# Second norm by adding a negated mean, two groups' products whole in fp32, and all four queues reordered

### What does this kernel compute?

```python
def wkv(k, v):                       # per batch and channel, over T
    e1, e2 = exp(pp - q), exp(u + k - q)
    y_t = (e1 * aa + e2 * v) / (e1 * bb + e2)
    ...                              # aa, bb decay by exp(-exp(time_decay)), add exp(k)*v, exp(k)

x = x + wkv(layernorm(x), ctx_v)
h = einsum('bsd,fd->bsf', layernorm(x), W1)
a = gelu(clip(round(h / 0.1), -32768, 32767) * 0.1)
x = x + einsum('bsf,df->bsd', a, W2)
```

### What was edited?

`WHOLE` goes from 1 to 2: the products of groups 0 and 1 are now in fp32. The second norm forms `-mean` on POOL and adds it where it subtracted the mean. And the calls of POOL, ACT, DVE and PE stand in another order (SyncE's is unchanged).

```diff
-    WHOLE = 1
+    WHOLE = 2
-        nmean = sb("nmean", [P, NB])
+        nmean = sb("nmean", [P, 2, NB])
...
-            def variance_of(k, g, st):
+            def moments_of(k, g, st):
                 b = batches(g)
                 PL.tensor_scalar(ve[:, k, b], st[:, b, 2], 1.0 / C, EPS, ALU.mult, ALU.add).then_inc(moments[k], 1)
-            def root_of(k, g):
-                b = batches(g)
+                PL.tensor_scalar(nmean[:, k, b], st[:, b, 1], -1.0, 1.0, ALU.mult, ALU.mult).then_inc(moments[k], 1)
+                pool.wait_ge(moments[k], 2 * (g + 1))
                 PL.tensor_tensor(root[:, k, b], ve[:, k, b], minus_half[:], ALU.pow).then_inc(rooted[k], 1)
...
             def roots2(g):
                 pool.wait_ge(stats2, g + 1)
-                variance_of(1, g, st2)
-                pool.wait_ge(moments[1], g + 1)
-                root_of(1, g)
+                moments_of(1, g, st2)
...
-                    last = PL.tensor_scalar(z[g % 2][:, i, :], xs[:, b, :], st2[:, b, 1:2], root[:, 1, b:b + 1],
-                                            ALU.subtract, ALU.mult)
+                    last = PL.tensor_scalar(z[g % 2][:, i, :], xs[:, b, :], nmean[:, 1, b:b + 1],
+                                            root[:, 1, b:b + 1], ALU.add, ALU.mult)
```

POOL's list, last half: `high_part(4)` to `high_part(7)` are gone, and `norm2(7)` comes before three more of the high parts:

```diff
             high_part(19)
+            roots2(7)
             high_part(20)
+            norm2(7)
             high_part(21)
             high_part(22)
             high_part(23)
-            roots2(7)
-            norm2(7)
             high_part(24)
```

DVE's list around the first `statistics2` (and `low_part(4)` to `low_part(7)` and `z_low(1)` are gone):

```diff
             scan(0, 1)
+            combine(0, 1)
             statistics1(4)
-            combine(0, 1)
             scan(1, 0)
+            products(0)
+            divide(0)
             combine(1, 0)
-            products(0)
+            add_attention(0)
+            statistics2(0)
             scan(1, 1)
-            divide(0)
+            statistics1(5)
+            combine(1, 1)
             scan(2, 0)
-            add_attention(0)
-            combine(1, 1)
-            statistics2(0)
+            statistics1(6)
             combine(2, 0)
```

PE's list near the last turn of z:

```diff
                 project(20, split=split)
+                turn_z(7)
+                project(21, split=split)
                 hidden(26, split=split)
-                project(21, split=split)
                 project(22, split=split)
-                turn_z(7)
+                hidden(27, split=split)
                 project(23, split=split)
-                hidden(27, split=split)
+                hidden(28, split=split)
                 project(24, split=split)
-                hidden(28, split=split)
```

More of the change, by code:

```diff
@@ L263, in norm1 @@
                 pool.wait_ge(stats1, g + 1)
[L264 to L267, removed]
+                moments_of(0, g, st1)
                 pool.wait_ge(rooted[0], g + 1)
-                PL.tensor_tensor(nmr1[:, b], nmean[:, b], root[:, 0, b], ALU.mult).then_inc(nmr1_ready, 1)
+                PL.tensor_tensor(nmr1[:, b], nmean[:, 0, b], root[:, 0, b], ALU.mult).then_inc(nmr1_ready, 1)
             def times_v(g):
@@ L306, in _ @@
             times_v(2)
+            norm1(4)
             times_v(3)
-            norm1(4)
             roots2(0)
@@ L312, in _ @@
             times_v(4)
+            times_v(5)
+            roots2(1)
+            norm2(1)
             norm1(6)
-            roots2(1)
-            times_v(5)
-            norm2(1)
             norm1(7)
@@ L320, in _ @@
             norm2(2)
-            high_part(4)
-            high_part(5)
             roots2(3)
-            high_part(6)
-            high_part(7)
+            times_v(7)
             norm2(3)
-            times_v(7)
+            high_part(8)
             roots2(4)
+            high_part(9)
             norm2(4)
-            high_part(8)
-            high_part(9)
             high_part(10)
             high_part(11)
+            roots2(5)
             high_part(12)
-            roots2(5)
+            norm2(5)
             high_part(13)
-            norm2(5)
+            roots2(6)
             high_part(14)
+            norm2(6)
             high_part(15)
             high_part(16)
-            roots2(6)
-            norm2(6)
             high_part(17)
@@ L442, in _ @@
             exp_k(1)
+            log_den(0, 0)
             exp_k(2)
-            log_den(0, 0)
+            reciprocal(0, 0)
+            log_den(0, 1)
+            weights(0)
+            reciprocal(0, 1)
+            weights(1)
             look_at_weights(0)
-            log_den(0, 1)
-            reciprocal(0, 0)
-            reciprocal(0, 1)
+            weights(2)
+            exp_k(3)
+            weights(3)
+            log_den(1, 0)
             look_at_weights(1)
[L450 to L457, removed]
             reciprocal(1, 0)
-            weights(3)
-            reciprocal(1, 1)
-            log_den(2, 0)
             weights(4)
-            copy_z(0)
-            reciprocal(2, 0)
             exp_k(4)
             weights(5)
+            log_den(1, 1)
+            copy_z(0)
+            reciprocal(1, 1)
+            weights(6)
+            look_at_weights(2)
+            weights(7)
+            quantise(0)
+            log_den(2, 0)
+            exp_k(5)
+            reciprocal(2, 0)
+            quantise(1)
             log_den(2, 1)
-            quantise(0)
-            weights(6)
             reciprocal(2, 1)
-            weights(7)
-            exp_k(5)
-            quantise(1)
             to_gelu()
@@ L480, in _ @@
             log_den(3, 0)
-            exp_k(6)
[L482 to L490, removed]
+            reciprocal(3, 0)
+            look_at_weights(3)
+            copy_z(1)
+            log_den(3, 1)
+            reciprocal(3, 1)
+            quantise(3)
+            log_den(4, 0)
+            exp_k(6)
             to_gelu()
@@ L493, in _ @@
             quantise(4)
+            gelu(4)
+            to_exp()
+            log_den(4, 1)
             quantise(5)
-            gelu(4)
-            gelu(5)
+            reciprocal(4, 0)
             quantise(6)
+            log_den(5, 0)
             copy_z(2)
[L499 to L502, removed]
+            reciprocal(4, 1)
             exp_k(7)
-            log_den(5, 0)
-            quantise(8)
             reciprocal(5, 0)
-            quantise(9)
             log_den(5, 1)
-            copy_z(3)
             reciprocal(5, 1)
             log_den(6, 0)
+            quantise(7)
             reciprocal(6, 0)
+            quantise(8)
+            to_gelu()
+            gelu(5)
+            gelu(6)
+            quantise(9)
+            copy_z(3)
+            gelu(7)
+            gelu(8)
             quantise(10)
+            gelu(9)
+            to_exp()
             log_den(6, 1)
+            reciprocal(6, 1)
             quantise(11)
-            reciprocal(6, 1)
             to_gelu()
-            gelu(8)
-            gelu(9)
+            gelu(10)
             quantise(12)
+            gelu(11)
             quantise(13)
-            gelu(10)
             copy_z(4)
-            gelu(11)
+            quantise(14)
             gelu(12)
-            quantise(14)
             gelu(13)
+            quantise(15)
             gelu(14)
[L529 to L538, removed]
             to_exp()
             log_den(7, 0)
+            quantise(16)
+            quantise(17)
+            log_den(7, 1)
+            copy_z(5)
+            reciprocal(7, 0)
+            quantise(18)
+            reciprocal(7, 1)
+            to_gelu()
+            gelu(15)
+            quantise(19)
+            gelu(16)
+            gelu(17)
+            gelu(18)
             quantise(20)
-            reciprocal(7, 0)
-            log_den(7, 1)
+            gelu(19)
+            gelu(20)
             quantise(21)
-            reciprocal(7, 1)
             copy_z(6)
-            to_gelu()
-            gelu(19)
             quantise(22)
-            gelu(20)
             quantise(23)
@@ L556, in _ @@
             quantise(25)
-            quantise(26)
+            copy_z(7)
             gelu(24)
             gelu(25)
-            copy_z(7)
+            quantise(26)
             quantise(27)
             gelu(26)
+            quantise(28)
             gelu(27)
-            quantise(28)
             gelu(28)
@@ L676, in _ @@
             statistics1(1)
+            statistics1(2)
             decay_rows()
-            statistics1(2)
             statistics1(3)
@@ L694, in _ @@
             combine(2, 0)
+            products(1)
             scan(2, 1)
-            statistics1(5)
+            divide(1)
             combine(2, 1)
             scan(3, 0)
-            products(1)
+            add_attention(1)
             combine(3, 0)
[L701 to L704, removed]
             products(2)
             statistics2(1)
+            scan(3, 1)
+            statistics1(7)
+            combine(3, 1)
             divide(2)
@@ L708, in _ @@
             scan(4, 0)
-            combine(3, 1)
-            statistics1(7)
+            add_attention(2)
```

(137 more changed lines are left out.)

### What did one profiled run look like?

The page is one execution under the profiler, slowest core; times in us unless marked ns, Lnnn a source line. Parts: engine busy times, 40 slices in busy tenths (PEclk is TensorE's granted clock), DMA queues, the critical chain, the costliest instruction groups (busy, mean ns, idle before and its releaser), DMA issues.

```text
span 115.7 us, 1982 instructions
## 1 busy us (share of the span) xinstructions
PE 88.8 (77%) x675; PEld 75.1 (65%) x675; DVE 91.0 (79%) x140; ACT 83.1 (72%) x155; POOL 78.8 (68%) x110
## 2 busy tenths in 40 slices
PE   0025672573999997899791899999999996799980
PEld 0013551453888896788590789888888884788850
DVE  0357799999989999999989925995999891574641
ACT  4233869893999999989989429766999935386700
POOL 4358840979945989958999803898990889747210
PEclk9999999999999999999999599999999999999998
DMA  3799999100000000000000020002002020041022
GB/s 81 249 330 362 365 387 347 56 0 0 3 6 0 3 3 0 0 0 6 0 0 0 0 91 0 6 0 91 0 6 91 5 89 0 0 139 48 0 96 96
DMA packets 7859, 8.54 MB, mean 74 GB/s; under 512 B 420, under 2 KB 7592, under 8 KB 7848
## 3 DMA queue, kind: packets, MB, share of 16 engines
q1 hardware_dynamic: 7840, 8.39, 21.8%
q10 hardware_dynamic: 8, 0.00, 0.0%
HBM read 6.29 MB, written 2.10 MB: 73 GB/s over the span
## 4 chain that ended last, share of the span: by engine, by line
PE 33%; DVE 22%; POOL 18%; issue 10%; DMA 8%; SPq 4%; POOLq 1%; ACT 1%
PE ps_h L868 15%; PE ps_o L893 14%; POOL z L289 9%; DMA xs<-in_x 8%; DVE state L617 7%; POOL act_hi L297 6%; DVE numden L626 3%; DVE st L579 3%; PE ps_z L843 2%; DVE quot L636 2%; DVE y_neg L644 2%; DVE xs L651 2%; SPq L214 2%; SPq L211 2%; PE ps_y L831 2%
## 5 line engine op out<-in xcount | busy, mean ns | idle before, releaser
L297 POOL TENSOR_SCALAR act_hi<-act 128x512 f16<-128x512 f32 x28 | 22.4, 799 | 14.5 <-ACT act L435 13.0
L868 PE MATMUL ps_h<-zT_hi,w1T 128*128 128x256 f16 x112 | 26.4, 276 | 0.7 <-DVE zT_lo L659 0.7
L893 PE MATMUL ps_o<-w2T,act_hi 128*128 128x256 bf16 x112 | 26.6, 275 | 0.1
L893 PE MATMUL ps_o<-w2T,act_lo 128*128 128x256 bf16 x112 | 26.6, 275 | 0.0
L868 PE MATMUL ps_h<-zT_lo,w1T 128*128 128x256 f16 x112 | 26.3, 276 | 0.0
L428 ACT ACTIVATE hq<-ps_h 128x512 int16<-128x512 f32 x32 | 18.9, 592 | 10.2 <-PE ps_h L868 9.9
L664 DVE SCALAR_TENSOR_TENSOR act_lo<-act,act_hi 128x512 f16<-128x512 f32 x28 | 19.9, 715 | 7.9 <-POOL act_hi L297 7.9
L289 POOL TENSOR_SCALAR z<-xs,st,root 128x256 f32<-128x256 f32 x16 | 22.7, 1426 | 0.7
L617 DVE TENSOR_TENSOR_SCAN state<-decay_row,ps_wkv 128x512 f32<-128x512 f32 x16 | 19.4, 1210 | 0.0
L435 ACT ACTIVATE act<-hq 128x512 f32<-128x512 int16 x32 | 19.2, 629 | 0.2
L579 DVE BATCH_NORM_STATS2 st<-xs 128x6 f32<-128x512 f32 x16 | 11.2, 698 | 7.4 <-DMA xs<-in_x 7.4
(11 more groups left out here) (61 smaller groups left out, 155.5 us busy)
## 6 DMA issues: line engine op xcount, KB each, us to landing
xs<-in_x SPq DMA_DIRECT2D x8, 256.0 KB, 7.5
ev_nat<-in_ctx SPq DMA_DIRECT2D x8, 256.0 KB, 6.6
w_nat<-in_L_ffn_W SPq DMA_DIRECT2D x2, 1024.0 KB, 8.8
out_dram<-xs SPq DMA_DIRECT2D x8, 256.0 KB, 2.1
par_rows<-in_L_xattn_time_decay ACTq DMA_DIRECT2D x1, 1.0 KB
par_rows<-in_L_xattn_time_first ACTq DMA_DIRECT2D x1, 1.0 KB
```

The source lines that it names most:

```text
L297: PL.tensor_scalar(act_hi[:, m % A_BUF, :], act[:, m % A_BUF, :], A_SCALE, 1.0, ALU.mult, ALU.mult).then_inc(hi_ready, 1)
L868: last = PE.matmul(ps_h[:, m % 2, j * GT:(j + 1) * GT], high_words(weights) if split else weights, part[g % 2][:, h * GT:(h + 1) * GT], st ...
L893: last = PE.matmul(ps_o[:, g % 2, i * C:(i + 1) * C], part[:, m % A_BUF, j * GT + i * T:j * GT + (i + 1) * T], weights, start=(f == 0 and ...
```

### How fast was the old version?

| what | value |
|---|---|
| median time of 3 runs | 117.81 us (116.53 to 119.49) |
| the profiled execution's own time | 117.51 us |
| its span | 115.7 us |
| busy PE / DVE / ACT / POOL | 88.8 / 91.0 / 83.1 / 78.8 us |
| chain that ended last, by engine | PE 33%, DVE 22%, POOL 18%, issue 10%, DMA 8% |
| POOL `nmean`, 128x2 | 193 ns each, x8 |
| one whole `project` step on PE, at 50.82 us | 1.89 us |
| one split `project` step on PE, at 67.51 us | 0.91 us |
| DVE `act_lo`, 128x512 | 715 ns each, x28 |

### What was expected?

No one engine bounds throughout: DVE up to about 60 us, then mostly PE. 7 us added, less 3 at the start, 4 middle, 3 to 4 end, 1 for z: 4 to 5 less, 113.5 us, range 110 to 117.5.

### Faster or slower?

Faster: a run takes 4.5% less time than it did.

The changed kernel takes 112.27 us (median of 4 runs, 111.55 to 112.78) against 117.93 us for the kernel before (4 runs): a ratio of 0.955, 95% interval 0.944 to 0.967, 5.7 us less. The ratio leaves out executions more than 1.5% above the fastest of the same kernel, so it can differ a little from the quotient of the medians. The profiled execution took 112.68 us, its span is 110.8 us.

A forecast was written before the change was run, and what follows sets the result against it.

The forecast's parts named there:

- 1 for the cheaper z at its chance: Second norm's z on POOL: 1 us less, counted for the chance that subtraction made z dear (POOL then gains up to 10).
- 3 at the start ... 3 to 4 at the end: New order: PE begins the network about 3 us earlier; the last z, no longer behind three high parts, saves 3 to 4.
- 3 more after 105: PE's idle time after 105 us, about 3 us, counted among the places where PE's added 7 us could go.
- Group 1 costs PE some 7 us: Group 1's eight hidden and project steps, whole instead of split, take PE about 0.85 us more each.
- 4 of the middle's waits: PE's idle time in the middle of the kernel takes up 4 us of the 7 us added.
- The way in which it would have ended slower: Group 1's fp32 steps meet DVE's saturated stretch, filling no middle idle time: about 121 us; chance of slower 0.10.

### Why the time came out as forecast though two of its terms did not

The main cause of the 5.7 us is the operation with which GpSimd forms z of the second norm. With only that changed (mean negated and added, old order, one whole group) the kernel took 110.8 us against 117.4, 6.6 us less; z's instruction fell from a median of 1227 ns to 558. With only that undone in the new kernel (same operands, `subtract` for `add`) z took 1224 ns instead of 560 and the kernel 114.9 us instead of 112.3. The new order gave 2.2 to 2.5 us, and the second whole group took 3.9 back once z was cheap. The 6.6 us are what the addition is worth by itself; beside a second whole group it is worth 2.3 to 2.6 us, no more than the order, because both the cheaper z and the whole group live on the same waits of TensorE: 23.5 us before, 17.8 with the addition alone, 16.0 with the whole group alone, 14.2 with both.

- The forecast was 113.5 us, range 110 to 117.5, with 4 to 5 us gained; 112.27 was measured. The direction and the sum were right. The sum was so by luck in part, because two errors of about the same size cancelled: the cheaper z was put some 5 us too low and the order some 4 us too high.
- **"1 for the cheaper z at its chance"** was the term that was mis-sized most. The prediction named the right mechanism, up to 10 us less for GpSimd if the subtraction was the reason, and then counted only 1 us, because no row told whether the operation or the scalars from memory made z dear. 11.8 us of GpSimd's time went, and the addition alone was worth 6.6 us of the whole. The rows that the prediction cited would have borne a larger weight: by their means z cost 5.6 ns a column and `act_hi` 1.6 (undisturbed, at 1.22 and 0.62 us, 4.8 and 1.2), and TensorE had waited 7.7 us for z. But which of the two it was took a run to tell.
- **"3 at the start ... 3 to 4 at the end"**, the two terms for the new order, came to 6 to 7 us, and the order was worth 2.2 to 2.5: 114.75 to 112.3 with the addition, 117.0 to 114.9 with the subtraction, both with two whole groups. TensorE did begin the network 3.3 us earlier, at 25.6 us instead of 28.9; 1.3 us of that belong to the cheaper z, as the addition alone in the old order began it at 27.6 us, and 2.0 to the order. The term for the end was the one that failed: there was less to take than it took. After 90 us TensorE of the kernel before waits once for longer than 0.1 us, the 1.6 us for the last z in the line below. The "3 more after 105" that the prediction counts as idle lies behind TensorE's last product (112.4 us, in a span of 115.7), and the changed kernel has the same 3.3 us there (107.5 of 110.8).

```profile
98.95 0.66 PE L843 MATMUL ps_z<-ident,z 128*128 128x128 f32 x4 [1.60 <-POOL z L289]
```

- **"Group 1 costs PE some 7 us"** was right: eight steps by the chain's pieces make 6.7 us. **"4 of the middle's waits"** as what hides them depends on what z costs, which the prediction did not say. With the dear z more was hidden than forecast: the second whole group alone changed nothing (117.0 against 117.6 us), its work filled TensorE's 5 us of gaps between 45 and 75 us, and over the span 7.4 us more of busy time met 7.5 us less of waits. With z cheap, 1.8 us of gaps were left between 30 and 90 us, the waits fell by only 3.6, and the group cost 3.9 us (110.8 to 114.75 in the old order), about 1 us more than the 3 that the forecast's 7 less 4 allow. The prediction added z's gain and the filling as independent terms, but a wait can be spent only once.
- The way in which it would have ended slower, fp32 steps that meet VectorE's saturated stretch and fill nothing, did not come. VectorE lost work with the same change (90.7 to 87.5 us busy in the old order with the addition): there it then idled 4 of 15 us between 45 and 60, where it had been full.

What stays open is whether the new order with one whole group, each list arranged for it, would beat 110.8 us. With the group split again and its parts put at the nearest places the new order took 123.7 us, with waits of 3.5, 3.4 and 4.5 us on TensorE for the low parts; that measures this placement and no more.

### What carries over to other kernels?

Two rows of one engine with the same kind of instruction and an unlike price for a column (here 4.8 and 1.2 ns) ask for a run that changes the operation alone; here the difference was the largest term of the sum. Idle time at the end of a span counts as a wait only if the engine still has work behind it. Idle time of an engine may be spent only once: if one part of a change shortens the waits and another is to be hidden in them, price the second against what the first leaves. And when several parts go into one change, measure the smallest alone, for here one edited operation did better in the old order than the full change.

### What did the runs show of the hardware that was not expected?

**Addition and subtraction have unlike prices on GpSimd.** `tensor_scalar` with two scalars for each partition over 128x256 fp32: 560 ns median as (add, mult), 1224 ns as (subtract, mult), with the same operands. With two columns, `ve` as (mult, add) and `nmean` as (mult, mult) both take 0.19 us at the median; no run here subtracts on so few columns.

**GpSimd's instructions last longer beside some of VectorE's.** In the kernel after, z's least is 552 and its most 1538 ns. The timeline at such a place (start us, us, instruction), first GpSimd, then VectorE:

```profile
52.61 2.08 POOL L283 TENSOR_SCALAR z<-xs,nmean,root 128x256 f32<-128x256 f32 x2
```

```profile
53.04 1.21 DVE L628 TENSOR_TENSOR quot<-numden,rden 128x1024 f32<-128x1024 f32 x1
```

Two z take 2.08 us where twice the median is 1.12; the 0.96 us over it falls in the time of VectorE's product of two fp32 operands. Two more pairs of z of this kernel are long, 1.61 us at 70.93 and 1.60 us at 86.82, and both run beside a VectorE `act_lo`, which reads two tensors in SBUF too (71.47 and 86.75 us). The pairs at 23.03, 36.25 and 63.18 us have only scans, statistics and `numden` beside them and take 1.10. The Trainium skill, GPSIMD Engine Reference, section 1 (Specifications), says that the interfaces to SBUF are shared with VectorE, with contention when an instruction there reads two SBUF inputs; the trace agrees with its 0.96 us, and no run here took the product away to prove it. In the kernel before, the two z at 60.08 us for which TensorE waited longest took 4.01 us where an undisturbed pair took 2.44, beside one such product and two `act_lo` (VectorE's low parts of the activation).

**A wait of TensorE also cost clock.** In the kernel before, the four turns of z after the longest wait:

```profile
64.14 1.11 PE L843 MATMUL ps_z<-ident,z 128*128 128x128 f32 x4 [2.86 <-POOL z L289]
```

They took 1.11 us where the same four take 0.66 after shorter waits, and the granted clock of that stretch is 0.89: TensorE idled, its clock fell to the lower level (1.2 for 2.4 GHz), and it was back within the stretch. It cost more than these four. The chain's pieces from there on, first in the kernel before, then with the addition alone, where the wait is 0.7 us at most and the clock of the stretch is 1.00:

```profile
64.14 1.11 PE ps_z L843 x4
65.26 0.43 PE ps_wkv L807 x2
65.69 0.43 PE ps_wkv L810 x2
66.11 1.40 PE ps_h L868 x8
```

```profile
54.91 0.66 PE ps_z L837 x4
55.56 0.87 PE ps_h L862 x8
56.44 0.22 PE ps_wkv L801 x2
```

That is 0.45, twice 0.21 and 0.53 us, 1.4 us together, and TensorE's busy time over the span is 1.1 us less with the addition alone for the same instructions. So about 1 us of the cheaper z's 6.6 is the clock's in these profiles. The same is seen behind the long gaps of the new order with the second group split, where the clock of the two stretches is 0.84 and 0.82 and single split products take 0.42 us instead of 0.28. How much the clock takes differs between executions: the fast runs of the kernel before have a mean granted clock of 0.952 to 0.997. The Trainium skill, TensorE: Matmul & The Clock Gate, Part 1, names 1.2 and 2.4 GHz as the two levels of the clock gate; the trace agrees, with a digit of 5 tenths in the one slice of the profile in which the clock fell.
